# Attention's shift: one 128 x 32 transpose and a gather over DRAM in place of four 32 x 32 transposes

**Profiler page.** One profiled execution on the slowest core, in us unless ns is written; L12 is line 12 of the kernel. 1 busy time (PEld: TensorE's weight loads), 2 busy tenths in 40 slices (PEclk: granted clock), 3 DMA queues, 4 the chain that ended last, 5 costly groups with the idle time before them and its releaser, 6 DMA issues. The chain is left out here.

```text
span 1538.5 us, 31611 instructions
## 1 busy us (share of the span) xinstructions
PE 1367.0 (89%) x10532; PEld 1010.5 (66%) x10532; DVE 1018.8 (66%) x2091; ACT 765.4 (50%) x1267; POOL 198.0 (13%) x224
## 2 busy tenths in 40 slices
PE   5969999999688999999927689999799999699998
PEld 4756556656476656656526568888577777478886
DVE  5747888888224888888639656566665666544544
ACT  2323777777321577777703345555353444245554
POOL 4100000000121000000046320010221221300000
PEclk9985999999898799999968789999899999789999
DMA  8994767765376567776442000000000000000000
GB/s 285 375 382 124 166 160 158 165 159 140 129 291 224 124 163 157 167 162 158 138 150 98 23 18 1 1 0 1 4 0 1 1 0 1 1 14 15 27 28 28
DMA packets 103077, 163.06 MB, mean 106 GB/s; under 512 B 10784, under 2 KB 53408, under 8 KB 101728
## 3 DMA queue, kind: packets, MB, share of 16 engines
q1 hardware_dynamic: 102112, 161.28, 37.2%
q0 software_dynamic: 896, 0.92, 0.3%
HBM read 94.01 MB, written 67.63 MB: 105 GB/s over the span
## 5 line engine op out<-in xcount | busy, mean ns | idle before, releaser
L811 DVE TENSOR_REDUCE block_max<-bank 128x4 f32<-128x512 f32 x640 | 404.5, 676 | 60.5 <-PE bank L870 58.3
L785 ACT ACTIVATE attn_probs<-bank 128x512 f32<-128x512 f32 x640 | 347.0, 598 | 192.4 <-PE bank L870 190.8
L877 PE MATMUL bank<-k,q 48*128 48x512 f32 (+3 forms) x1024 | 313.0, 403 | 27.2 <-PEq L278 12.4
L890 PE MATMUL bank<-q,k 49*128 49x512 f32 (+3 forms) x1024 | 299.1, 372 | 2.3 <-issue 0.9
L1278 ACT ACTIVATE spare<-bank,ffn_bias_e,ffn_share 128x512 f32<-128x512 f32 x256 | 198.9, 779 | 189.4 <-PE bank L1372 164.2
L1372 PE MATMUL bank<-xt_sb,ffn_w 128*128 128x512 f32 (+1 forms) x1024 | 286.9, 403 | 6.4 <-POOL rounded L1256 6.4
L1316 DVE TENSOR_TENSOR spare<-spare 128x512 f32<-128x512 f32 x224 | 154.2, 691 | 175.0 <-ACT spare L1278 175.0
L890 PEld LDWEIGHTS bank<-q,k 49*128 49x128 f32 x1024 | 165.5, 193 | 98.1 <-ACT attn_probs L785 87.9
L1372 PEld LDWEIGHTS bank<-xt_sb,ffn_w 128*128 128x128 f32 x1024 | 194.8, 192 | 51.5 <-POOL rounded L1256 6.6
L877 PEld LDWEIGHTS bank<-k,q 48*128 48x128 f32 x1024 | 171.7, 199 | 49.9 <-DVE block_max L811 29.8
L870 PE MATMUL bank<-later,pick 64*128 64x128 bf16 (+2 forms) x1280 | 204.1, 244 | 0.0
(11 more groups left out here) (147 smaller groups left out, 1619.1 us busy)
## 6 DMA issues: line engine op xcount, KB each, us to landing
k<-k_parts SPq DMA_DIRECT2D x128, 192.0 KB, 3.6
q<-q_parts SPq DMA_DIRECT2D x128, 192.0 KB, 4.3
attn_v<-v_ones SPq DMA_DIRECT2D x64, 256.0 KB, 3.8
weighed<-attn_raw SPq DMA_DIRECT2D x64, 256.0 KB, 2.0
q_parts<-qkv_out_parts SPq DMA_DIRECT2D x16, 512.0 KB, 5.9
k_parts<-qkv_out_parts SPq DMA_DIRECT2D x16, 512.0 KB, 5.4
v_ones<-qkv_v SPq DMA_DIRECT2D x8, 1024.0 KB, 7.6
spare<-weighed SPq DMA_DIRECT2D x32, 256.0 KB
```

The lines of the kernel that those rows point to most:

```text
L785: act.activation(probs[r % 2][:, u, :], exp_bank[exp_bank_of(r, u)][:, :], ACT.Exp, scale=SCALE).then_inc(s_exp_read, 1)
L811: dve.tensor_reduce(out, blocks, AX.X, ALU.max).then_inc(s_max_read, 1)
L877: pe.matmul(max_bank[bank_of(u)][:, c:c + w], q[r][at:at + ROWS, h, qt * P:(qt + 1) * P], k[r][at:at + ROWS, h, 0:w], start=(c == 0), stop ...
L890: pe.matmul(exp_bank[exp_bank_of(r, u)][:, c:c + w], k[r][at:at + ROWS + 1, h, kt * P:(kt + 1) * P], q[r][at:at + ROWS + 1, h, kt * P:S], ...
```

**Timings so far.**

| what | before |
|---|---|
| median of 3 runs | 1542.68 us (1538.69 to 1552.23) |
| the profiled execution | 1540.06 us, its span 1538.5 us |
| TensorE busy over the span | 1367.0 us (89%) |
| VectorE busy over the span | 1018.8 us (66%) |
| ScalarE busy over the span | 765.4 us (50%) |
| first and last transfer of shifts into q | issued at 123.4 and 756.5 us |
| 160 to 270 us, inside the first attention stage | TensorE busy 106.97 of 110 us, VectorE 97.87, ScalarE 79.63; granted clock 1.00; DMA share 0.70 |

**Computes.**

```python
# x: 8 x 512 x 256, float32; 16 heads of 16 channels
def causal_attn(q, k, v):                       # called twice: with q, then with q2
    scores = einsum('bthd,bshd->bhts', q, k) / sqrt(16)
    scores = where(tril, scores, -inf)
    return einsum('bhts,bshd->bthd', softmax(scores), v)

q, k, v = split(layernorm(x) @ Wqkv.T + b)
q2 = conv1d(causal_attn(q, k, v))               # 3 taps over the tokens
x = x + causal_attn(q2, k, v) @ out_w.T + out_b
x = x + ffn(layernorm(x))
x = x + distance_attention(layernorm(x))
x = x + ffn(layernorm(x))
```

**Patch.** VectorE turns a group's shifts with one transpose instruction on all 128 rows by 32 columns, which turns each 32 x 32 block where it stands: row 32a + c of the result has, for block a, column c of the input. Four blocks then lie one under another instead of side by side. A new first transfer stores them into a DRAM tensor (128 rows of 128 bytes, two buffers by turns). SyncE waits for its end, and a second transfer reads 16 rows in four blocks of 128 bytes each and puts them into the rows of q. In SyncE's order the load of v stands between the two.

```diff
+        self.shifts = nc.dram_tensor("shifts", [2, P, SQUARE], F32, kind="Internal").ap()
...
-        self.shift_rows = small("shift_rows", [SQUARE, P])
+        self.shift_turned = small("shift_turned", [P, SQUARE])
...
                 def store_shifts(i, r):
-                    sp.wait_ge(s_shift_rows, i + 1)
+                    sp.wait_ge(s_shift_turned, i + 1)
+                    sp.dma_start(sh.shifts[r % 2], shift_turned[r % 2][:, :]).then_inc(s_shift_out[r % 2], 16)
+
+                def place_shifts(i, r, turn):
+
+                    sp.wait_ge(s_shift_out[r % 2], 16 * (2 * turn + r // 2 + 1))
+                    rows = sh.shifts[r % 2].rearrange("(a c) t -> c a t", c=SQUARE)[0:GH * TT]
                     sp.dma_start(heads.place(q[r], ROWS, [[TILE * heads.ROW, TILES], [1, heads.ROW]]),
-                                 shift_rows[r % 2][0:GH * TT, :]).then_inc(s_shifted[r], 16)
+                                 rows.rearrange("(j c) a t -> j c a t", j=TILES)).then_inc(s_shifted[r], 16)
...
                 heads.load(sp, 0, 2)
                 store_shifts(0, 0)
                 heads.load(sp, 0, 3)
+                place_shifts(0, 0, 0)
...
                         load_v(turn + (r + 1) // RING, (r + 1) % RING)
+                        place_shifts(i + 1, (r + 1) % RING, turn + (r + 1) // RING)
...
-                def shift_to_rows(i, r):
+                def turn_shift(i, r):
                     dve.wait_ge(s_shift, i + 1)
-                    for a in range(0, P, SQUARE):
-                        ins = dve.transpose(shift_rows[r % 2][:, a:a + SQUARE], shift[r % 2][a:a + SQUARE, :])
-                    ins.then_inc(s_shift_rows, 1)
+                    dve.transpose(shift_turned[r % 2][:, :], shift[r % 2][:, :]).then_inc(s_shift_turned, 1)
```

More of the change, by code:

```diff
@@ L26 @@
 NEG = -1e30
+SQUARE = 32
 SPLITS = 2
@@ L499, in sums_of @@
     return weighed[bass.ds(NG * b, NG), :, 1, 0].rearrange("g h (n t) -> (g h) n t", t=H * S // P)
-SQUARE = 32
 class HeadBuffers:
@@ L525, in __init__ @@
         self.conv_w = buffers.conv_w
-        self.block_max, self.shift, self.shift_rows = buffers.block_max, buffers.shift, buffers.shift_rows
+        self.block_max, self.shift, self.shift_turned = buffers.block_max, buffers.shift, buffers.shift_turned
         self.q, self.k, self.q_parts, self.k_parts = buffers.q, buffers.k, q_parts, k_parts
@@ L670, in attention @@
         probs = [sb(f"probs{i}", [P, UNITS, S]) for i in two]
-        block_max, shift, shift_rows = heads.block_max, heads.shift, heads.shift_rows
+        block_max, shift, shift_turned = heads.block_max, heads.shift, heads.shift_turned
         raw = [sb(f"raw{i}", [P, S]) for i in two]
@@ L678, in attention @@
         s_max_made, s_max_read = sem("max_made"), sem("max_read")
-        s_shift, s_shift_rows = sem("shift"), sem("shift_rows")
+        s_shift, s_shift_turned = sem("shift"), sem("shift_turned")
+        s_shift_out = [sem(f"shift_out{i}") for i in two]
         s_shifted = [sem(f"shifted{i}") for i in ring]
@@ L831, in _ @@
                 shift_down(0, 0)
-                shift_to_rows(0, 0)
+                turn_shift(0, 0)
                 maxima(1, 1, range(UNITS))
@@ L838, in step @@
                         shift_down(i + 1, r + 1)
-                        shift_to_rows(i + 1, r + 1)
+                        turn_shift(i + 1, r + 1)
                     if far:
```

**Effect.** Run time went up by 5.2%.

| what | before | after |
|---|---|---|
| median time of 4 runs | 1543.36 us (1538.69 to 1552.23) | 1625.57 us (1620.10 to 1630.96) |
| ratio | | 1.0524, 95% interval 1.0493 to 1.0555 |
| the profiled execution, its span | 1540.06 us, 1538.5 us | 1629.79 us, 1628.2 us |
| TensorE busy, x instructions | 1367.0 us, x10532 | 1409.9 us, x10532 |
| VectorE busy | 1018.8 us | 988.9 us |

What follows compares the result with a forecast made beforehand. TensorE was taken to set the pace in the attention stages, at 8.26 us a step; waiting for the placing adds 1.05 us in some 62 of 64 groups, or 65 us, giving 1608 us (1562 to 1665).

Steps and rivals of the forecast that it cites:

- The store stands behind the q loads and lands at 6.5 to 7.0 us: Attention stages: the new store, issued 2.8 us into the step, queues behind two q loads and lands at 6.5 to 7.0 us.
- The placing lands 8.8 to 9.7 us into the step: Attention stages: the second transfer, issued once the store lands, takes at least 2.0 us and lands at 8.8 to 9.7 us.
- v is gone by then: Attention stages: the load of v, issued about 3.6 us into the step, is finished at 7.4 us, not delaying the placing.
- The small pieces: Both new transfers move 128-byte pieces; with these, the placing was put at 8.8 to 9.7 us into the step.
- I count nothing for VectorE: VectorE's four transposes (0.84 us) become one of 0.2 to 0.6 us; VectorE has slack, so no gain is counted.
- A step becomes 9.3 us, 1.05 us more: Attention stages: a step grows from 8.26 to about 9.3 us in some 62 of 64 groups, 65 us in all.
- The load of k marks the start of TensorE's step: Attention stages: SyncE's issue of the k load was taken as TensorE's step start, giving 8.26 us from load to load.
- The strongest case for the other side: Store not held up, landing in 2.0 us; placing lands at 7.2 us, no step waits, VectorE saves 0.1 us: 1537 us.

**Why the prediction was right, and what it left out.**

The prediction was that the changed kernel would take 1608 us (1562 to 1665) and that a second transfer in series would make TensorE wait in each step. It took 1625.57 us, and that is what it waits for, though in 39 of 64 steps and not in each. The total came near because two misses partly offset each other: the path of the transfers was put a little too long, and the slower clock behind the waits was left out.

- **The main cause.** TensorE's step can't begin before the shifts lie in q, and after the change SyncE issues the transfer that puts them there only when the store to DRAM has landed, some 7 us into a step of 8.3. TensorE then waits 59.8 us in all for the shifts (waits of its matmuls and of its weight loads laid over each other), against 0.4 us before. Measured from TensorE's first matmul of a step, the next group's shifts are in q after 7.5 us before and after 9.1 us in the changed kernel (medians over the steps, the landing taken from the semaphore's last increment), and the mean step at full clock took 8.2 us before: the 0.7 us to spare became 0.9 us too late. With both transfers kept but the placing made to read the shifts of the group before, so that it waits for no fresh store, the kernel took 1554.15 us (one execution): some 70 of the 82 us are gone.
- **"The store stands behind the q loads and lands at 6.5 to 7.0 us": right.** It is issued at 2.8 us and takes a median of 4.0 us, which makes 6.8. Issued ahead of the loads, the same store lands in 1.4 us. The Trainium skill, "DMA: Bandwidth & Descriptors", section "Queues, rings and completion order", says that on each DMA engine the descriptors of a ring are consumed in order; the 4.0 and 1.4 us agree with it. Its section "Anatomy of one DMA — SWDGE (gpsimd) path" puts the fixed cost of a transfer issued by GpSimd at about 2.0 us; this 16 KB store is issued by SyncE and its 1.4 us are below that, so for it the measurement decides.
- **"The placing lands 8.8 to 9.7 us into the step": right, at its lower end.** The median placing is issued 6.9 us behind the first load of k and releases TensorE 2.1 us later, at 9.0. "v is gone by then" isn't quite so: issued at 3.5 and landing in 3.8 us, v lands at 7.3, after the placing's issue, which cost nothing visible.
- **"The small pieces" were not part of it.** With 512-byte rows over DRAM in place of 128-byte ones (and the four transposes back), the store still took 4.0 us and the kernel 1631.66 us (one execution); with the 128-byte pieces put straight into q from SBUF, 1542.13 us.
- **"I count nothing for VectorE": right.** One transpose takes 0.21 us where four took 0.84, VectorE is busy 30 us less, and with this half of the change alone the ratio is 0.9987 (0.9965 to 1.0008).
- **"A step becomes 9.3 us, 1.05 us more": the term that was too small.** From load of v to load of v, 62 steps took 598.9 us after and 515.1 us before, 9.66 and 8.31 us each, so 1.35 us more. The landing at 9.0 us explains some 0.8 us of that. What failed is that the term took TensorE's work to last as long as before. Behind a wait of 3.30 us the granted clock stood at the lower level, 1.2 GHz, and a set of 16 matmuls took 1.93 us instead of 1.07. Often two kinds of step take turns: one of 9.9 to 11.5 us at full clock, with TensorE busy for 8.2 of them and waiting at its end, then one of 9.3 us or more, busy throughout at a mean granted clock of 0.82 or less. The granted clock was below 0.98 in 23 of 62 steps, against 4 before. The Trainium skill, "TensorE: Matmul & The Clock Gate", section "HAM oscillation — how this bites in real kernels", describes a kernel that waits for a transfer in each round and starts the next round's matmuls at half clock every time. The trace shows the same, but not in every round: many steps behind a wait kept the full clock.
- **How much of the loss is clock.** TensorE's idle time grew by 46.8 us and its busy time, for the same instructions, by 42.9. In one stretch after, 754.20 to 827.24 us, the clock was granted almost throughout (0.98), and eight steps took 73.04 us, 9.13 each, near the predicted 9.3. At that pace 62 steps would be 51 us longer than before instead of 84, so about 33 us is an estimate of the clock's share. That stretch is one piece of one execution, so the figure is rough. The run with four spare matmuls ahead of the wait bears on it: with some 55 us of work added (part of it in time that TensorE would have stood still) it took 1606.59 us, 19 us less than the changed kernel. Its granted clock was 0.92 over the span against 0.91. Added work saves no time by itself, so the clock's share is real and at least some 19 us; the run doesn't give its size.
- **"The load of k marks the start of TensorE's step": only nearly.** Before, the load of k was issued a median of 1.0 us behind TensorE's first matmul of the step; in the changed kernel, where TensorE waits, 0.1 us ahead of it. There the loads can be held up themselves, since they stand behind the placing and its wait in SyncE's order: TensorE ended a step at 192.3 and the next loads were issued at 194.69. How much of the loss this feedback makes wasn't tried by itself.
- **The strongest case for the other side** asked for a store that isn't held up by the loads. It isn't enough: with the store issued ahead of the loads, and landing in 1.4 us, the kernel still took 1582.64 us. The placing then stood in the queue behind the bulk loads and took a median of 3.7 us until it released TensorE, instead of 2.1, so that the shifts were in q 8.5 us after the step's first matmul. With the placing ahead of the load of v as well the kernel took 1553.21 us, 0.6% above before. The placing was no faster then (4.0 us), but it was issued 3.37 us behind its store instead of 4.14, and the shifts were in q after 8.2 us, the length of a step before. The clock was below 0.98 in 5 steps there and in 13 with the store alone moved, so part of these 29 us is clock too.

**What to carry to other kernels.**

When a transfer is replaced by two that depend on each other, add up the time at which each is issued, not only how long each takes: the first lands behind whatever its queue was given ahead of it (4.0 against 1.4 us here), so does the second (3.7 to 4.0 against 2.1 us), and the issuing engine, which waits for it, holds up all that it has still to issue. Try the order before judging the idea: the first transfer ahead of the bulk loads and the second ahead of the load of v made 5.2% into 0.6% here. Compare the time at which the last one lands with the length of a step, not the sum of the waits. And where a new wait falls on TensorE, look at the granted clock of the steps behind it, since the wait can be paid for a second time there.

**What the runs showed of the hardware.**

- A 128 x 32 float32 transpose on VectorE takes 0.21 us, as much as one of 32 x 32 (0.20 us).
- TensorE's clock fell to 1.2 GHz again and again inside the attention stages though no wait for the shifts was longer than 3.3 us, and in the run with the spare matmuls though none was longer than 1.5 us. It didn't fall behind every such wait: with the placing ahead of v, waits of up to 1.6 us, 31.1 us in all, left the granted clock at 1.00 in nearly all steps.
- A 16 KB store to DRAM in 128 pieces lands in 1.4 us when nothing large stands ahead of it, and in 4.0 us behind two loads of 192 KB of q and two of k, although all transfers together kept the DMA engines busy for a share of only 0.57 over the stage.
- An 8 KB transfer from DRAM into q, issued by SyncE with nothing large just ahead of it, released TensorE after 2.1 us, and right behind the loads of k and q after 4.0 us, or after 3.7 us where the 256 KB of v stood between (medians of the steps that waited).
